# An adaLN block with attention: the two gates spread over the partitions by transfers through device memory instead of by TensorE

## The edit

Both gates are now written as columns to a small tensor in device memory, 128 x 4 numbers each, and read back from there to all 128 partitions. Both transfers of a gate are issued by SyncE, each after a wait. The load of the weights of the second gate (GATE2) now comes after the transfers of the first. The numbers arrive in the order (partition, tile), so that those who use them read them with a stride of four elements. The two groups of four PE turns (`rows_of`) and ACT's copy are gone. In the calls, `gate_bias` comes after `normalise(4)` instead of before `normalise(2)`, `second_gate` stands before `statistic_columns(0)`, the last dot product of GATE2 stands before `residual(0)`, and the products that lay the mask into the score banks (`masks`) are split off from `scores` and called earlier for three of the four units.

```diff
--- before.py
+++ after.py
@@ -91,7 +91,8 @@
         wT = sb("wT", [P, DT, D], F32R)
         h2_hi = sb("h2_hi", [P, DT, NT], F32R)
         h2_lo = sb("h2_lo", [P, DT, NT], F32R)
-        ga_rows = sb("ga_rows", [P, D])
+        gate_rows = sb("gate_rows", [P, 2, D])
+        gate_line = nc.dram_tensor("gate_line", (2, P, DT), F32, kind="Internal").ap()
         silu_rows = sb("silu_rows", [P, D])
         FOLD = 40
         fold_c = sb("fold_c", [P, DT, FOLD], F32R)
@@ -165,8 +166,8 @@
         gate_step, gate_done, gate2_step, gate2_done = sem("gate_step"), sem("gate_done"), sem("gate2_step"), sem("gate2_done")
         bq8_done, bv_done, bo2_done = sem("bq8_done"), sem("bv_done"), sem("bo2_done")
         last_norm_done = sem("last_norm_done")
-        ga_ready, pwg_done, pbg_done = sem("ga_ready"), sem("pwg_done"), sem("pbg_done")
-        ga_done, gb_ready = sem("ga_done"), sem("gb_ready")
+        pwg_done, pbg_done = sem("pwg_done"), sem("pbg_done")
+        gate_out, gate_in = [sem(f"gate_out{g}") for g in range(2)], [sem(f"gate_in{g}") for g in range(2)]
 
         st1, ag1, var1, rstd1, xn1_done = sem("st1"), sem("ag1"), sem("var1"), sem("rstd1"), sem("xn1_done")
         halo_sums, halo_norms, t1_ready = sem("halo_sums"), sem("halo_norms"), sem("t1_ready")
@@ -240,7 +241,13 @@
         def both(c):
             return [slice(c.start + i, c.stop + i, c.step) if isinstance(c, slice) else slice(c + i, c + i + 1) for i in range(2)]
 
-        GA_BANK, GB_BANK = 6, 1
+        def by_tile(rows):
+            return rows.rearrange("q (d p) -> q d p", p=P)
+        def gates_of(g, tiles=slice(0, DT)):
+            return gate_rows[:, g, :].rearrange("q (p d) -> q d p", d=DT)[:, tiles, :]
         HALVES = [slice(0, D // 2), slice(D // 2, D)]
         COLUMN_PARTS = [[slice(0, D)], HALVES]
 
@@ -284,7 +291,17 @@
             sp.dma_start(pw_raw[:, :], proj_w).then_inc(pw_in, 16)
             sp.dma_start(pb_rows[:, :], proj_b.to_broadcast((P, D))).then_inc(pb_in, 16)
             sp.dma_start(wo_w[:, :, :], wo).then_inc(wo_in, 16)
+            def spread_gate(g, done):
+                sp.wait_ge(done, 1)
+                sp.dma_start(gate_line[g], gates[:, g, :]).then_inc(gate_out[g], 16)
+                sp.wait_ge(gate_out[g], 16)
+                sp.dma_start(gate_rows[:, g, :], gate_line[g:g + 1].rearrange("o p d -> o (p d)").to_broadcast((P, D))).then_inc(gate_in[g], 16)
+            spread_gate(0, gate_done)
             load_late(GATE2)
+            spread_gate(1, gate2_done)
 
             sp.wait_ge(out0_ready, 1)
             sp.dma_start(out[blk(0), :], xr[:, 0, :]).then_inc(out_sent, 16)
@@ -454,14 +471,14 @@
 
             def gate_projection():
 
-                pool.wait_ge(ga_done, 1)
+                pool.wait_ge(gate_in[0], 16)
                 pool.wait_ge(pw_in, 16)
-                nc.gpsimd.tensor_tensor(pw_gated[:, :], ga_rows[:, :], pw_raw[:, :], ALU.mult).then_inc(pwg_done, 1)
+                nc.gpsimd.tensor_tensor(by_tile(pw_gated[:, :]), gates_of(0), by_tile(pw_raw[:, :]), ALU.mult).then_inc(pwg_done, 1)
 
             def gate_bias():
 
                 pool.wait_ge(pb_in, 16)
-                nc.gpsimd.tensor_tensor(pb_rows[:, :], ga_rows[:, :], pb_rows[:, :], ALU.mult).then_inc(pbg_done, 1)
+                nc.gpsimd.tensor_tensor(by_tile(pb_rows[:, :]), gates_of(0), by_tile(pb_rows[:, :]), ALU.mult).then_inc(pbg_done, 1)
 
             def residual_bias(b):
 
@@ -480,11 +497,11 @@
             scale_product(3)
             normalise(1)
             gate_projection()
-            gate_bias()
             normalise(2)
             normalise(3)
             fold_scales()
             normalise(4)
+            gate_bias()
             normalise(5)
             fold_columns()
             normalise(6)
@@ -492,8 +509,8 @@
             pool.wait_ge(last_norm_done, 1)
             residual_bias(1)
             fold_parts()
+            second_gate()
             statistic_columns(0)
-            second_gate()
             statistic_columns(1)
 
         @block.scalar
@@ -649,8 +666,6 @@
             values(3)
             queries(7)
             exponentials(1, range(HB // 2, HB))
-            act.wait_ge(ga_ready, 1)
-            nc.scalar.copy(ga_rows[:, :], bank[GA_BANK][:, :]).then_inc(ga_done, 1)
             part_sums()
             exponentials(2)
             exponentials(3)
@@ -867,8 +882,8 @@
             def gated(b, n, ns):
 
                 dve.wait_ge(y16_done, 1 + b + n)
-                dve.wait_ge(gb_ready, 1)
-                nc.vector.tensor_tensor(gy[:, b, ns], y16[:, b, ns], bank[GB_BANK][:, ns], ALU.mult).then_inc(gy_done, 1)
+                dve.wait_ge(gate_in[1], 16)
+                nc.vector.tensor_tensor(by_tile(gy[:, b, ns]), by_tile(y16[:, b, ns]), gates_of(1, slice(ns.start // P, ns.stop // P)), ALU.mult).then_inc(gy_done, 1)
 
             def last_add(b, n, ns, done):
 
@@ -925,10 +940,10 @@
             late_dot(GATE2, 0)
             late_dot(GATE2, 1)
             late_dot(GATE2, 2)
+            late_dot(GATE2, 3)
             residual(0)
             norm2_statistics(0)
             low_columns(0, range(DT))
-            late_dot(GATE2, 3)
             residual(1)
             norm2_statistics(1)
             low_columns(1, range(DT))
@@ -1079,20 +1094,27 @@
                 ts, ns = blk(i // 2), slice((i % 2) * D, (i % 2 + 1) * D)
                 nc.tensor.matmul(bank[V_BANK[i]][:, :], c[:, 2, ts], w_qkv[:, 2, ns], start=True, stop=True).then_inc(v_ready, 1)
 
+            def masks(u):
+                if u == 0:
+                    pe.wait_ge(mask_done, 3)
+                    pe.wait_ge(q_done, 3)
+                    key_tile_free(2)
+                elif u == 1:
+                    pe.wait_ge(q_done, 7)
+                    key_tile_free(6)
+                else:
+                    pe.wait_ge(exp_done, 2 * u - 2)
+                for half in range(2):
+                    nc.tensor.matmul(s_bank(2 * u + half)[:, :], ident_b[:, :], mask[:, :, :].rearrange("p h k -> p (h k)"),
+                                     start=True, stop=False, skip_group_check=True)
             def scores(u):
                 jb = HB * (u % 2)
-                if u == 0:
-                    pe.wait_ge(mask_done, 3)
                 if u < 2:
                     pe.wait_ge(q_done, jb + HB)
                     pe.wait_ge(k_act_done, len([j for j in K_ON_ACT if j < jb + HB]))
                     pe.wait_ge(k_dve_done, len([j for j in K_ON_DVE if j < jb + HB]))
-                else:
-                    pe.wait_ge(exp_done, 2 * u - 2)
-                for half in range(2):
-                    nc.tensor.matmul(s_bank(2 * u + half)[:, :], ident_b[:, :], mask[:, :, :].rearrange("p h k -> p (h k)"),
-                                     start=True, stop=False, skip_group_check=True)
                 for n in range(HB):
                     for half in range(2):
                         es = slice(half * E, (half + 1) * E)
@@ -1204,6 +1226,7 @@
             for j in (2, 3, 4):
                 for m in range(2):
                     qk_tile(j, m)
+            masks(0)
             scores(0)
             for m in range(2):
                 qk_tile(5, m)
@@ -1216,17 +1239,16 @@
             for m in range(2):
                 qk_tile(7, m)
 
-            pe.wait_ge(v_done, 4)
-            pe.wait_ge(gate_done, 1)
-            rows_of(gates[:, 0, :], bank[GA_BANK]).then_inc(ga_ready, 1)
+            masks(1)
             pe.wait_ge(q_done, JT)
             transpose_probs(0)
             scores(1)
             transpose_probs(1)
+            masks(2)
             scores(2)
-            pe.wait_ge(ga_done, 1)
             outputs(0)
             transpose_probs(2)
+            masks(3)
             scores(3)
             transpose_probs(3)
             pe.wait_ge(wo_in, 16)
@@ -1260,8 +1282,6 @@
             turn_columns(1, 1)
             low_products(0, 0, range(2, DT))
             fold_product(0, 0)
-            pe.wait_ge(gate2_done, 1)
-            rows_of(gates[:, 1, :], bank[GB_BANK]).then_inc(gb_ready, 1)
             for n in range(2):
                 high_products(1, n, range(DT))
             turn_statistics(1)
```

More of the change, by code:

```diff
@@ L1080, in values @@
                 nc.tensor.matmul(bank[V_BANK[i]][:, :], c[:, 2, ts], w_qkv[:, 2, ns], start=True, stop=True).then_inc(v_ready, 1)
-            def scores(u):
-                jb = HB * (u % 2)
+            def masks(u):
                 if u == 0:
                     pe.wait_ge(mask_done, 3)
[L1086 to L1089, removed]
+                    pe.wait_ge(q_done, 3)
[3 more added lines that the diff above has]
+                    key_tile_free(6)
                 else:
@@ L1095, in scores @@
                                      start=True, stop=False, skip_group_check=True)
+            def scores(u):
+                jb = HB * (u % 2)
+                if u < 2:
+                    pe.wait_ge(q_done, jb + HB)
```

(2 more changed lines are left out.)

## The computation

```python
x = L0_attn_inputs                                   # (2, 1024, 512)
mod = (silu(L0_c) @ L0_wmod).reshape(2, 6, 1, 512)
sa, ca, ga, sb, cb, gb = (mod[:, i] for i in range(6))
ga = (2 * (ga >= 0) - 1) * maximum(abs(ga), 0.25)
gb = (2 * (gb >= 0) - 1) * maximum(abs(gb), 0.25)
h = layernorm(x) * (1 + ca) + sa
# attn: conv of 3 taps (512 -> 3*128), q/k/v of 16 heads x 64, causal softmax in
# blocks of 128 tokens, wo (1024 -> 128), then @ proj_w (128 -> 512) + proj_b
x = x + ga * attn(h)
h = layernorm(x) * (1 + cb) + sb
x = x + gb * ffn(h)      # ffn: (weight * scales per group of 128) in f16 inputs, result cast to f16
```

## Baseline

| | before |
|---|---|
| time, median of 2 runs | 71.15 us (71.05 to 71.24) |
| time of the profiled execution | 71.16 us |
| span of its slowest core | 69.4 us (cores: 67.8 to 69.4) |
| granted TensorE clock, the slowest core | 0.987 |
| PE busy | 61.6 us (89%), 429 matmuls |
| weight loads of PE | 46.3 us (67%) |
| DVE busy | 51.3 us (74%) |
| ACT busy | 42.1 us (61%) |
| POOL busy | 34.7 us (50%) |
| bytes moved by DMA | 12.96 MB, mean 187 GB/s |

### One profiled run, no edit

One profiled execution on the slowest core, in us unless ns is written; L12 is line 12 of the kernel. 1 busy time (PEld: TensorE's weight loads), 2 busy tenths in 40 slices (PEclk: granted clock), 3 DMA queues, 4 the chain that ended last, 5 costly groups with the idle time before them and its releaser, 6 DMA issues.

```text
span 69.4 us, 1438 instructions; the slowest of 8 cores (67.8 to 69.4 us)
## 1 busy us (share of the span) xinstructions
PE 61.6 (89%) x429; PEld 46.3 (67%) x431; DVE 51.3 (74%) x151; ACT 42.1 (61%) x142; POOL 34.7 (50%) x78
## 2 busy tenths in 40 slices
PE   3999999999395999999999999799899999999800
PEld 1332777999275998858466759499588599769500
DVE  3078389967599757967866967999999589599560
ACT  0765938360929217742999969999936685174410
POOL 5865920000438600084089999775599946533000
PEclk9999999999999999999999999999999999999995
DMA  0989999999999999999999996100000000000322
GB/s 0 259 193 237 303 330 298 320 277 350 333 343 371 350 338 317 338 342 330 334 176 144 253 301 248 71 0 0 0 0 0 9 0 0 0 0 5 131 96 76
DMA packets 3757, 12.96 MB, mean 187 GB/s; under 512 B 547, under 2 KB 803, under 8 KB 3238
## 3 DMA queue, kind: packets, MB, share of 16 engines
q1 hardware_dynamic: 3456, 12.72, 59.7%
q10 hardware_dynamic: 294, 0.16, 0.9%
HBM read 12.35 MB, written 0.52 MB: 186 GB/s over the span
## 4 chain that ended last, share of the span: by engine, by line
PE 56%; DMA 18%; ACT 7%; SPq 6%; issue 4%; POOL 3%; DVE 3%; ACTq 0%
DMA cw<-conv_w 18%; PE bank L1066 8%; PE bank L995 6%; PE bank L1112 5%; PE bank L1143 5%; PE bank L1080 5%; PE bank L1099 5%; PE bank L1130 4%; SPq L256 3%; PE bank L1189 3%; PE bank L1182 3%; PE bank L1155 2%; ACT mod_area L585 2%; PE bank L1094 2%; PE bank L1169 2%
## 5 line engine op out<-in xcount | busy, mean ns | idle before, releaser
L995 PE MATMUL bank<-k_area,cw 128*128 128x128 f32 x72 | 10.1, 279 | 1.9 <-ACT k_area L545 1.9
L585 ACT ACTIVATE mod_area<-bank,neg_max 128x128 f32<-128x128 f32 x32 | 11.3, 383 | 0.7 <-DVE neg_max L810 0.6
L995 PEld LDWEIGHTS bank<-k_area,cw 128*128 128x128 f32 x72 | 9.1, 192 | 2.4 <-DMA cw<-conv_w 1.2
L453 POOL TENSOR_TENSOR mod_area<-mod_area,row_inv 128x512 f32<-128x512 f32 x7 | 7.3, 1040 | 4.7 <-DVE row_inv L814 4.6
L704 DVE SCALAR_TENSOR_TENSOR late_w<-late_w,bank 128x512 f32<-128x512 f32 x14 | 9.2, 674 | 0.0
L1066 PE MATMUL bank<-c,w_qkv 128*128 128x256 f32 x32 | 7.7, 382 | 0.0
L585 ACT ACTIVATION_READ_ACCUMULATOR mod_area<-bank,neg_max 128x1 f32 x32 | 7.1, 222 | 0.0
L1066 PEld LDWEIGHTS bank<-c,w_qkv 128*128 128x128 f32 x32 | 5.9, 190 | 1.8 <-issue 1.0
L356 POOL TENSOR_TENSOR u_sum<-cw 128x256 f32<-128x256 f32 x3 | 2.3, 758 | 9.3 <-DMA cw<-conv_w 9.3
L954 PE MATMUL bank<-zeros 128*128 128x512 bf16 x14 | 5.8, 590 | 1.2 <-DVE zeros L717 1.2
L704 DVE SCALAR_TENSOR_TENSOR mod_area<-mod_area,bank 128x512 f32<-128x512 f32 x8 | 5.5, 683 | 1.4 <-PE bank L947 1.0
(11 more groups left out here) (145 smaller groups left out, 144.0 us busy)
## 6 DMA issues: line engine op xcount, KB each, us to landing
late_w<-mod_late SPq DMA_DIRECT2D x4, 1024.0 KB, 23.4
mod_area<-mod SPq DMA_DIRECT2D x4, 512.0 KB, 11.3
w_qkv<-wqkv SPq DMA_DIRECT2D x3, 512.0 KB, 15.8
cw<-conv_w SPq DMA_DIRECT2D x2, 576.0 KB, 9.7
cw<-conv_w SPq DMA_DIRECT2D x3, 384.0 KB, 13.6
xr<-x SPq DMA_DIRECT2D x2, 256.0 KB, 3.1
w<-ffn_w SPq DMA_DIRECT2D x1, 512.0 KB, 17.0
wo_w<-wo SPq DMA_DIRECT2D x1, 512.0 KB, 24.5
```

The lines of the kernel that those rows point to most:

```text
L453: nc.gpsimd.tensor_tensor(p, p, row_inv[:, w, :].unsqueeze(2).to_broadcast((P, HB, P)), ALU.mult).then_inc(norm_done, 1)
L585: ins = nc.scalar.activation(prob[:, w // 2 % 2, (w % 2) * HB + k, :], heads_of(s_bank(w))[:, k, :], ACT.Exp, bias=neg_max[:, w, k:k + 1], ...
L995: return nc.tensor.matmul(conv_part(m, i), weights, ht[:, d, i, :], start=d == 0 and i == DIRECT0, stop=d == DT - 1, skip_group_check=True)
```

## Measured

Change in run time: +16.0%.

The changed kernel takes 82.67 us (median of 11 runs, 81.85 to 82.90), the kernel before 71.26 us on the same chip. The ratio is 1.160, with a 95% interval of 1.156 to 1.164: 11.4 us slower. The prediction was 73.7 us, and its range ended at 75.2 us. Times are medians of all runs, while ratios compare the fast runs alone, those in which no group of cores ran slower at a lower clock.

The account below looks back on a forecast made before the run. The prediction took the chain of waits to run almost only through PE, held up by POOL's `normalise(2)`: 3.3 us late, less 0.6 and 0.1 us saved, gives +2.6 us, so 73.7 us, range 71.9 to 75.2.

Parts of the forecast that it names:

- the side: Whole kernel: slower by over 2%, chance 0.80; within 2%, 0.14; faster by over 2%, 0.06.
- the price of the two transfers of a gate: First gate, ready at 37.0 us: write lands near 42.5 us, broadcast ends at 45.0 us; second gate: two of some 2 us.
- The chain through `normalise(2)`, and the queue: Attention stage: first write queues behind loads, landing near 42.5 us; POOL's `normalise(2)` starts 3.3 us late, PE stands still.
- The price of the broadcast: First gate's read to all partitions: 0.4 us of issue, then about 2.1 us, as the store of the same size.
- POOL's product with the rows: `gate_projection` on POOL, ahead of `normalise(2)`: 1.26 us after the broadcast, so `normalise(2)` starts near 46.3 us.
- The slow clock: PE's work behind its wait for `normalise(2)`: no term for a slower clock; PE was to be full again later.
- The second gate: End of the kernel: transfers fit between about 57.6 and 63.0 us, and PE gains 0.58 us from its removed turns.
- `gate_bias`, the masks and the load of GATE2: Moved `gate_bias` gives nothing back; earlier masks fill nothing; GATE2 lands near 49 us, ahead of its use at 52.5 us.

## Review

### Why the prediction was wrong: the side was right, the size was 11.4 us where 2.6 us were forecast

The main cause of the 11.4 us is the first gate. POOL's product with the gate rows stands ahead of `normalise(2)` in POOL's fixed order, and it had to wait until a write and a broadcast through device memory, one after the other, were done. With only this gate spread by transfers the kernel took 80.39 us against 71.14 us, 9.25 us more. With the second gate alone it took 74.36 us, 3.2 us more. With the waiting product moved behind `normalise(4)` and everything else as changed, it took 76.63 us, 6.0 us less than 82.67 us.

Three terms of the prediction's sum failed: the price of the two transfers of a gate, the slower clock behind PE's wait, which it left out, and the second gate, which it counted as a gain.

- **The chain through `normalise(2)`, and the queue: right.** The prediction said that the first write would sit behind the loads already queued and land near 42.5 us; it landed at 42.2 us on the slowest core (39.5 to 42.2 us on the eight). It said that PE would stand meanwhile, some 3.3 us; PE stood 7.2 us.
- **The price of the broadcast: wrong, 3.0 us too low.** "About 2.1 us, as the store of the same size did", and 0.4 us of issue, made 2.5 us; it took 5.5 us on the slowest core and 6.7 us with the first gate alone. So `normalise(2)` was 6.2 us late instead of 3.3 us. A store of 256 KB writes 128 different rows; this read takes the same row of device memory 128 times, just after it was written in pieces of 16 bytes. With 128 rows of a weight read instead, behind a write in pieces of 512 bytes, the read at the second gate took 2.6 us (5.1 us before that edit) and the kernel 77.94 us. Which of these differences makes the read slow was not tried apart. A nearer row for the price than the store was the kernel's own broadcast of `proj_b` before the change: while rows of 2 KB, its own and those of `proj_w`, were moved, the rate of the loads fell from over 330 to 144 GB/s. It gives no time of its own, but it was a sign against 2.1 us.
- **POOL's product with the rows: 1.26 us expected, 1.51 us measured.** It now reads the rows four elements apart; with the first gate left on PE, and its rows in order, the product took 1.27 us.
- **The slow clock: a missing term of about 2 us.** The forecast priced PE's work behind its wait as before. After the 7.2 us of standing still PE was granted 0.50 of its clock until about 56 us. With products of zeros in the wait the clock stayed at 1.00 and the kernel took 80.75 us, 1.9 us less.
- **The second gate: wrong, 3.2 us slower by itself where a gain of 0.6 us was counted.** "From about 57.6 us to 63.0 us, enough for two of some 2 us": with this gate alone by transfers it was ready at 57.4 us, but write and broadcast took 4.4 and 4.6 us on the slowest core, and the first gated product started at 66.5 us. PE's saved 0.58 us was worth nothing, because PE no longer ended last. With a weight read in place of the gate row, and so quicker transfers, none was left on the chain of waits at the end. The gated products themselves went from 0.69 to 1.06 us and, for the halves, from 0.42 to 0.60 us, reading the gate from SBUF and four elements apart, where it came from PSUM and in order.
- **`gate_bias`, the masks and the load of GATE2: no cost seen in the changed kernel's chain.** That moving `gate_bias` (POOL's product of the gate rows with the bias) behind `normalise(4)` gives nothing back was right: with the first gate left on PE, POOL then stood idle 1.31 us and started `normalise(2)` at 42.92 us instead of 43.02 us. The products are cheap only in that gap of POOL. With both put behind `normalise(6)` PE's long wait was gone and the kernel still took 77.41 us, as their 3.45 us then delayed the second gate.

With the terms as measured in the spans the sum is 6.2 us (first gate, to the start of `normalise(2)`) + 2.2 us (slow clock: 12.16 us instead of 9.95 us between the turns of `normalise(2)` and `project(0)`) + 2.7 us (from there to the end, the second gate's transfers) = 11.1 us, from 69.4 to 80.5 us.

Why the write took 1.4 us on some cores and up to 4.4 us on others stays open. In three of the five runs with a second gate written in 16-byte pieces, the changed kernel among them, one write of each pair of cores was slow, and by the cores' own clocks its neighbour was reading its row at the time. In the other two both writes of five out of eight pairs took 2.2 to 2.9 us, and of two writes in a pair at most one can meet the other's read. With pieces of 512 bytes every second write took 1.5 to 1.6 us, in a run that changed the read as well.

### What to carry to other kernels

Price a transfer by a row that has the same pattern at both ends, not only the same bytes, and two dependent transfers as two full latencies on top of whatever is queued ahead of them. In an engine's fixed order, ask what stands behind the instruction that will wait, and by when it is due: a long wait costs its own length there, and more if PE's clock falls meanwhile, as it did here when PE stood 7.2 us and also when it stood 4.7 us. Moving the instruction later is no way out by itself, as the same work then stood ahead of the second gate. Saving 1 us of PE is worth nothing once PE no longer ends last.

### What the runs showed of the hardware that was not expected

- Reading one 2 KB row of device memory, just written in pieces of 16 bytes, into 128 partitions took 4.4 to 7.8 us on the eight cores; reading 128 rows of 2 KB of a weight took 2.5 to 3.9 us from the same place in the program.
- A write of 128 x 16 bytes took 1.4 us on some cores and up to 4.4 us on others. On the slowest core of the changed kernel its bytes passed 0.8 to 1.1 us after the issue, and it landed after 3.6 us; the read behind it moved its first bytes 1.9 us after its issue.
- The slow and the quick writes lie side by side in pairs of neighbouring cores. The Trainium skill ("HBM Reference", Specifications (TRN2)) states that the two cores of a pair share one domain of device memory and its bandwidth. That the cores of a pair disturb each other agrees with the trace, but bandwidth does not look like the limit: core 0 moved at most 179 GB/s in any 0.275 us of its read, while its loads had moved up to 354 GB/s over 2 us.
- The Trainium skill ("DMA: Bandwidth & Descriptors", Specifications) puts the smallest piece for full rate at 512 bytes. At their best, transfers this small show no such step in latency: 16-byte pieces landed in 1.4 us, 512-byte pieces in 1.5 to 1.6 us. But only 16-byte pieces were ever slower than that at the second gate, and no run here tells whether their size is the reason.
- After 7.2 us of standing still PE was granted 0.50 of its clock, the level of 1.2 GHz, until about 56 us, while it worked without a pause, and then 1.00 again. With 30 products of zeros in the wait it stayed at 1.00.
